# A sparse-attention and feed-forward layer on eight cores: first-group band products one slot later, V emptied by ScalarE, the first head's mod products later

**Trace summary.** How to read it: one execution, slowest core, us unless ns; L and a number is a source line. 1 busy time by engine, 2 the same in 40 slices (tenths; PEclk the granted TensorE clock), 3 DMA queues, 4 the chain that set the end, 5 groups by cost and what they waited for, 6 DMA issues and landing times.

```text
span 2539.4 us, 44152 instructions; the slowest of 8 cores (2529.5 to 2539.4 us)
## 1 busy us (share of the span) xinstructions
PE 2336.4 (92%) x16848; PEld 1279.4 (50%) x16848; DVE 844.0 (33%) x2633; ACT 492.2 (19%) x824; POOL 138.0 (5%) x261
## 2 busy tenths in 40 slices
PE   2467999998999998899999999999999999999999
PEld 2345666666666666544444444444444444444444
DVE  5625666656666666725400100001000010000000
ACT  4402333333333333335300000000000000000000
POOL 1011001000000000100000000000000000000000
PEclk9979999999999999899999999999999999999999
DMA  9977445554544332394345444454544449555530
GB/s 236 234 126 130 89 80 98 104 105 89 97 84 89 56 66 57 78 229 126 75 75 82 70 82 74 76 82 69 83 73 77 81 69 174 114 110 116 116 67 34
DMA packets 60012, 252.09 MB, mean 99 GB/s; under 512 B 7712, under 2 KB 8224, under 8 KB 45472
## 3 DMA queue, kind: packets, MB, share of 16 engines
q0 software_dynamic: 37008, 184.76, 44.1%
q1 hardware_dynamic: 22800, 64.51, 8.0%
HBM read 404.63 MB, written 16.78 MB: 166 GB/s over the span
## 4 chain that ended last, share of the span: by engine, by line
PE 75%; DMA 11%; DVE 7%; issue 3%; ACT 2%; DVEq 0%; SPq 0%; POOL 0%; ACTq 0%; POOLq 0%
PE PS L952 35%; PE PS L968 17%; PE PS L662 7%; PE PS L676 6%; DMA ARENA<-ARENA 5%; PE PS L756 3%; DMA ARENA<-xtok 3%; DMA ARENA<-wmod 2%; PE PS L873 1%; PE PS L843 1%; DMA ARENA<-xoT 1%; DVE ARENA L1345 1%; PE PS L734 1%; DVE ARENA L1173 1%; PE PS L810 1%
## 5 line engine op out<-in xcount | busy, mean ns | idle before, releaser
L952 PE MATMUL PS<-ARENA 128*128 128x512 bf16 x4096 | 884.4, 379 | 3.5 <-DVE ARENA L1455 3.5
L952 PEld LDWEIGHTS PS<-ARENA 128*128 128x128 bf16 x4096 | 400.6, 98 | 487.0 <-issue 4.2
L968 PE MATMUL PS<-ARENA 128*128 128x512 bf16 x2048 | 442.2, 379 | 0.0
L662 PE MATMUL PS<-ARENA 128*128 128x512 bf16 x1440 | 362.1, 399 | 0.3 <-DMA ARENA<-wqkv 0.3
L1455 DVE TENSOR_TENSOR ARENA<-ARENA,PS 128x512 bf16<-128x512 bf16 x128 | 87.8, 687 | 774.1 <-ACT ARENA L1097 774.1
L968 PEld LDWEIGHTS PS<-ARENA 128*128 128x128 bf16 x2048 | 200.4, 98 | 241.6
L676 PE MATMUL PS<-ARENA 128*128 128x128 bf16 x4096 | 255.8, 221 | 12.2 <-DVE ARENA L1227 12.2
L1047 ACT ACTIVATE ARENA<-PS 128x512 bf16<-128x512 f32 x288 | 171.7, 597 | 478.1 <-PE PS L843 469.3
L676 PEld LDWEIGHTS PS<-ARENA 128*128 128x128 bf16 x4096 | 239.7, 99 | 19.5 <-issue 16.4
L1097 ACT ACTIVATE ARENA<-PS 128x512 bf16<-128x512 f32 x128 | 76.3, 597 | 782.6 <-PE PS L952 782.2
L662 PEld LDWEIGHTS PS<-ARENA 128*128 128x128 bf16 x1440 | 138.7, 102 | 148.6 <-issue 26.6
(11 more groups left out here) (114 smaller groups left out, 1286.7 us busy)
## 6 DMA issues: line engine op xcount, KB each, us to landing
ARENA<-wu POOLq DMA_DIRECT2D x64, 1024.0 KB, 9.8
ARENA<-wmod POOLq DMA_DIRECT2D x96, 512.0 KB, 13.8
ARENA<-wl POOLq DMA_DIRECT2D x32, 1024.0 KB, 9.5
ARENA<-wqkv POOLq DMA_DIRECT2D x48, 512.0 KB, 8.0
ARENA<-xtok SPq DMA_DIRECT2D x16, 1024.0 KB, 18.3
ARENA<-ARENA SPq DMA_DIRECT2D x96, 128.0 KB, 4.2
ARENA<-wo POOLq DMA_DIRECT2D x16, 512.0 KB, 24.9
ARENA<-xoT SPq DMA_DIRECT2D x16, 512.0 KB, 14.4
```

Of the source, the lines that this page charges most:

```text
L662: mm = e.matmul(bank(F_BANK[t]), wqkv_sb[:, n % 2, part, dc, :], hT[:, dc, i * 512:(i + 1) * 512], start=(dc == 0), stop=(dc == NDC - 1))
L952: mm = e.matmul(bank(2 * ((k + 2) % 4) + proj), wu_sb[:, hc % 4, proj, dc, :], h2[:, hf, dc, :], start=(dc == 0), stop=(dc == NDC - 1))
L968: mm = e.matmul(bank((2 * dc + hf + 4) % 8), wl_sb[u % 8][:, hl, :], act_at(part * 32 + hl)[:, hf * 512:(hf + 1) * 512], start=(part == 0 ...
```

**Starting point.**

- time, median of 3 runs: 2736.76 us (2548.5 to 2897.83)
- profiled execution, its own time: 2540.97 us
- its span, slowest core: 2539.4 us (cores 2529.5 to 2539.4)
- TensorE busy (matmul): 2336.4 us, 92%
- VectorE busy: 844.0 us, 33%
- ScalarE busy: 492.2 us, 19%
- granted TensorE clock, mean of a core: 0.974 to 0.978
- start and 16 heads, by the time line: about 0 to 1060 us
- VectorE and ScalarE busy in 600 to 700 us: 62.29 and 33.09 us

**Reference program.**

```python
mod = (silu(c) @ wmod).reshape(4, 6, 1, -1)      # sa, ca, ga, sb, cb, gb; ga, gb clamped away from 0
h = layernorm(x) * (1 + ca) + sa
q, k, v = rope(h @ Wq), rope(h @ Wk), h @ Wv;  g = sigmoid(h @ Wg)    # three gates for each head
p_cmp = softmax(q @ mean64(k).T * scale)         # 32 block means;  o_cmp = p_cmp @ mean64(v)
sel   = top_k(p_cmp + 2 * own_block, 8)          # blocks of keys that each query sees
o_slc = softmax(q @ k.T * scale, keys of sel, causal) @ v
o_swa = softmax(q @ k.T * scale, causal, at most 64 back) @ v
x = x + ga * ((o_cmp * g0 + o_slc * g1 + o_swa * g2) @ Wo)
h = layernorm(x) * (1 + cb) + sb
x = x + gb * ((gelu(h @ w_gating[0]) * (h @ w_gating[1])) @ w_linear)
```

**Modification.** The first four band products of a head (W 0 to 3) go from slots 3 and 4 to slot 4, for all heads but the first. All V tiles are emptied by ScalarE with an activation in place of VectorE's copy, and whoever waits for V waits for ScalarE's count. In the start VectorE's list is left with the three ropes of head 0. In head 0 the two mod products (MG) go from slots 3 and 9 to slots 8 and 12, so that slot 3 has the row transposes (T) alone.

```diff
-PV_AT = {3: [("W", 0), ("W", 1)], 4: [("W", 2), ("W", 3)], 5: [("W", 4), ("D", 0), ("D", 1)],
+PV_AT = {4: [("W", 0), ("W", 1), ("W", 2), ("W", 3)], 5: [("W", 4), ("D", 0), ("D", 1)],
          6: [("D", 2), ("D", 3)], 7: [("D", 4)],
          9: [("W", 5), ("W", 6)], 10: [("W", 7), ("W", 8), ("W", 9)],
...
     if h < 12:
-        at[3] = [("MG", h, 0)]
-        at[9] = [("MG", h, 1)]
+        at[3 if h else 8] = [("MG", h, 0)]
+        at[9 if h else 12] = [("MG", h, 1)]
     if h == 0:
-        at[3] = [("T", 0, 0), ("T", 0, 1)] + at[3]
+        at[3] = [("T", 0, 0), ("T", 0, 1)]
...
-ACT_KINDS = ("Q", "K", "VC", "OT", "T", "GT", "SC")
-DVE_KINDS = ("V", "MG", "SC")
+ACT_KINDS = ("Q", "K", "V", "VC", "OT", "T", "GT", "SC")
+DVE_KINDS = ("MG", "SC")
...
-            e.wait_ge(f_evV, DVE_NO[("V", h, 3)])
+            e.wait_ge(f_evA, ACT_NO[("V", h, 3)])
...
+            elif kind == "V":
+                e.activation(V_sb[:, n % 2, 4 * i:4 * i + 4, 0:128],
+                             src.rearrange("p (c d) -> p c d", c=4), AF.Copy).then_inc(f_evA, 1)
...
-            if kind == "V":
-                e.tensor_copy(V_sb[:, n % 2, 4 * i:4 * i + 4, 0:128],
-                              bank(F_BANK[t]).rearrange("p (c d) -> p c d", c=4)
-                              ).then_inc(f_evV, 1)
-            elif kind == "MG":
+            if kind == "MG":
...
-        drain(("V", 0, 0))
-        drain(("V", 0, 1))
-        rope(0, 0)
-        rope(0, 1)
-        drain(("V", 0, 2))
-        rope(0, 2)
-        drain(("V", 0, 3))
+        for i in range(3):
+            rope(0, i)
```

More of the change, by code:

```diff
@@ L744, in wo_tile @@
             if u < 2:
-                e.wait_ge(f_evV, DVE_NO[("V", H - 1, 3)])
+                e.wait_ge(f_evA, ACT_NO[("V", H - 1, 3)])
                 e.wait_ge(f_evA, ACT_NO[("OT", H - 1, 0)])
@@ L851, in pv_band @@
             if p == 0:
-                e.wait_ge(f_evV, DVE_NO[("V", h, 3 if h < H - 1 else 2)])
+                e.wait_ge(f_evA, ACT_NO[("V", h, 3 if h < H - 1 else 2)])
                 if h == 0:
```

**Forecast.** TensorE, 92% busy, bounds the kernel; its waits cap the gain. 12 (V) + 4 (band products) + 8 (first head) + 2 (ropes) - 3 (evacuations) = 23 us, from 2541 to 2548.5 us: 2520 us, 2500 to 2546 in 8 cases of 10.

**After the run.** Change in run time: -1.2%.

| | before | after |
|---|---|---|
| time, median | 2736.76 us ahead of the prediction, 2642.63 us with one more run | 2516.11 us (2513.83 to 2517.19, 4 runs) |
| the two lowest runs of before | 2546.51 and 2548.5 us, profiled execution 2540.97 us | |
| ratio after to before | | 0.9876, 95% interval 0.9852 to 0.9899 |
| span of the profiled execution, slowest core | 2539.4 us | 2515.6 us |

The ratio leaves out the runs of 2736.76 and 2897.83 us, since in other runs of this kernel as long as these (2838.99 and 2901.09 us) the cores of one die show a granted clock of 0.815 to 0.873 and those of the other about 0.974. So the change saves 1.24% (1.01 to 1.48), some 31 us of 2547. The forecast figure, 2520 us, came within 4 us of the measured one. The sum behind it, 23 us, was too small, and several of its parts were not the measured ones.

The account below looks back on a forecast made before the run.

Parts of the forecast that it names:

- The V tile's term: Heads: the fourth V tile's wait for VectorE to empty a bank, 12.2 us in 14 pieces, goes nearly whole; 12 us.
- the ropes' term: Start: ropes that no longer queue behind V on VectorE give 2 us.
- +4 us for the band products: Heads: two short products (0.28 us) slide behind the Q tile that starts the swap chain; at best 4 us over 15 heads.
- -3 us for ScalarE's evacuations: Heads and start: 64 evacuations of 0.6 us on ScalarE may hold up a few exponentials, costing about 3 us.
- its base of about 2543 us: Whole kernel: time counted from the 2541 us of the profiled execution and the 2548.5 of the lowest run.
- That TensorE's waits bound the change, and the dense layers stay: Whole kernel: gain comes from TensorE's own waits, up to about 1060 us; the two dense layers behind stay untouched.
- That the largest wait of the heads, for `combine`, would stay: Heads: second token group's band product, slot 9, keeps its wait for VectorE's combine, 41.9 us in 15 pieces.
- That the first head gives 8 us with its mod products moved: First head: the 4.6 us weight wait, VectorE's 6.80 us idleness and about 1.9 us of slow matmuls go; 8 us.

**Why the forecast time was right and its sum too small.**

The cause of the measured saving, 1.24% or some 31 us, is three queues that no longer stand in TensorE's way. The V tile's copy stood behind the ranking in VectorE's list (13.8 us in 13 heads; another 2.8 us about the last head). The first head's filler and masks stood behind a mod product whose weights had not come (8.6 us). The first ropes stood behind V in the start (3.8 us, and 2.1 in the first head).

The step of the prediction that failed is the pricing of the sum's terms; the mechanism of the three gains that came was right. The V tile's term was put at 12 us, the listed total of that wait, and measured 16 to 20 us; the ropes' term was put at 2 us and measured 3.8 in the start and nearly 6 with the first head. Two more terms were next to nothing: +4 us for the band products, and -3 us for ScalarE's evacuations, which had no row behind it. That these two nearly cancel is luck. So the sum was 8 us too small, and as its base of about 2543 us was 4 us below the 2547 of the runs, the time came within 4 us, which is luck too. And it was put down as a time: beside the median of before that stood on record, 2736.76 us, it amounts to 8% less, over six times what was measured. Step by step:

1. **That TensorE's waits bound the change, and the dense layers stay: right.** Behind the heads the kernel took 1478.6 us before and 1479.3 after; all of the gain lies ahead.
2. **That the largest wait of the heads, for `combine`, would stay: right.** It was 41.9 us and is 44.9. It hangs on a chain that the change does not touch: the swap by DMA, the rope that waits for it, and `combine` behind that rope in VectorE's list.
3. **That two band products sliding behind the Q tile give up to 4 us: not borne out.** With this move alone the kernel took 2542.74 us against 2545.61, ratio 0.9993 (0.9982 to 1.0004), and the wait that it was to shorten was 37.3 us in 13 heads against 37.7. It is the same work between the same two events; an upper bound was put into the sum as if it were an estimate.
4. **That the V tile's wait goes, 12 us: right in mechanism, too small in size.** With V on ScalarE in heads 1 to 15 alone the time fell by 16 to 20 us (ratio 0.9938). The wait itself, 11.8 us in 13 heads, is gone, but the stretch about it, from the score product to the row transposes, shrank by 13.8: in one head from 8.47 to 7.44 us, 1.03 for a listed wait of 0.87. So the row of a wait says less than the gap costs. Another 2.8 us came about the last head: there V's copy had stood ahead of a mask, and without it TensorE's wait for that masked product fell from 2.10 to 1.51 us, behind which the clock no longer fell (in one core 5.70 us of products became 3.98). That the engine does not matter for the wait was shown by leaving V on VectorE and only putting it ahead of the ranking: 16.5 us (ratio 0.9935), with the same 7.44 us.
   The PSUM page of the Trainium skill (PSUM — Partial Sum Buffer, Engine vs sequencer instructions) states that the queues of ScalarE and VectorE are strictly first in, first out; the traces agree, since before the change VectorE's copy of a V tile came right behind a ranking of 4.1 us that it did not need.
5. **That the first head gives 8 us with its mod products moved: right.** That move alone gave 8.6 us (0.9966), the first head 66.9 to 59.6 us. In the profiled cores the 4.6 us of waiting for weights are about half of it; the other half are a bank that VectorE freed late (2.2 us) and filler at half speed (1.9 us), less 0.6 us given back in a later wait.
6. **That the ropes of the start give 2 us once V is out of VectorE's list: too small.** From the first V tile to the first block-mean product the start took 24.2 us before, 20.4 with V on ScalarE everywhere, and 24.3 with V on ScalarE only from the second head on. With the first head (64.9 against 67.0 us in those two kernels) it is nearly 6 us.
7. **That ScalarE's 64 evacuations cost 3 us by holding up exponentials: no such cost was seen.** ScalarE is 34.3 us busier, and TensorE waits 0.3 us more for a scores bank that ScalarE empties, and no more for the exponential that frees the bank of the second row transposes (8.6 against 8.7 us). The wait for `combine`, where late exponentials could show, was 37.1 to 38.9 us in 13 heads with V on ScalarE and 36.1 to 40.1 with V on VectorE. ScalarE had room: before, in one head, it stood idle 1.5 to 2.8 us ahead of each exponential in the slots where V is made.

The sum had 4 + 12 + 8 + 2 - 3 = 23 us. The three parts of the change alone measured 24 (V on ScalarE), 8.6 (mod products) and 2 (band products, not told from 0), 34 us, each with an interval of some 3 to 5 us either way, and all together 31 (26 to 38). The parts add up within that.

**The base.** The forecast counted from the low end of before, 2541 to 2548.5 us, and that was the right base: the runs of before beside the experiments had a median of 2545.61 us. Beside the median of 2736.76 us in the table of before, however, the same 2520 us reads as a saving of 8%, which no term of the sum stood for. Measured was 1.24%. A forecast on a scattered base should state its ratio beside its time.

What stays open: some 3 us of the 17.0 that heads 1 to 13 lost, between the second group's band product and the score product, which may be scatter; and why the mod weights of the first head are waited for less (2.87 against 4.05 us) when the ropes of the start come sooner.

**What to carry to other kernels.**

Look at what stands ahead of a short evacuation in its engine's list: a 0.7 us copy behind a 4 us ranking costs the producer a gap in each round, and moving it ahead in the same list was worth about as much in these heads as moving it to another engine (16.5 us against 16 to 20). Work that waits for a late load does not belong in the stage where everything else is ready; its cost is more than its wait, as all that is behind it in order waits too. The listed time of a wait can be less than what its removal gives (11.8 us listed, 13.8 us gained about it). Before a term goes into a sum, see whether the bound it removes is the one that ends last: the same work moved between two fixed events gave nothing.

**What the runs showed of the hardware.**

One evacuation of 128x512 from PSUM took 596 ns on ScalarE and 684 ns on VectorE, in means of 64 (lines L1011 after and L1227 before):

```profile
L1011 ACT ACTIVATE ARENA<-PS 128x512 bf16<-128x512 f32 x64 | 38.1, 596 | 38.4 <-PE PS L676 36.6
...
L1227 DVE CAST ARENA<-PS 128x512 bf16<-128x512 f32 x64 | 43.8, 684 | 42.6 <-PE PS L676 42.6
```

The Trainium skill's page on VectorE (VectorE: DVE Perf Modes, Specifications) has ScalarE sitting closer to PSUM than VectorE; the trace agrees in that ScalarE took 88 ns less for this shape, and no run here shows that nearness is the reason.

Not every wait costs clock. Stretches of one head of before (us, busy of PE, PEld, DVE, ACT and POOL, granted clock, DMA share, GB/s):

```profile
662.00:686.00 24.00, 24.00 (x208) 13.80 (x207) 11.77 (x50) 9.40 (x17) 3.72 (x7) 1.00 0.95 170
686.00:691.00 5.00, 1.21 (x11) 0.55 (x10) 4.67 (x25) 1.20 (x2) 0.00 (x0) 0.83 0.09 31
691.00:696.00 5.00, 5.00 (x43) 2.24 (x42) 4.69 (x14) 0.00 (x0) 0.53 (x1) 0.50 0.46 70
696.00:705.00 9.00, 9.00 (x138) 8.06 (x137) 5.17 (x18) 3.58 (x6) 0.00 (x0) 0.99 0.24 52
...
656.00:660.00 4.00, 2.88 (x46) 2.65 (x47) 2.79 (x9) 1.17 (x2) 0.00 (x0) 1.00 0.00 0
```

In the five microseconds behind TensorE's wait of 3.79 us for `combine` the granted clock is 0.50, the lower level of 1.2 GHz, and back at 0.99 from 696 on; behind the V tile's 0.87 us it stays at 1.00, the level of 2.4 GHz. So the V wait cost its gap and little more, and the wait for `combine`, which this change left, costs its 3.79 us and some 2 us of slow products after it in that head (4.00 us for nine that take 2.10 elsewhere). In the last head's stage, behind TensorE's wait of 2.10 us for a masked product, the clock fell on 5 of 8 cores of before (0.80 over the next 8.5 us of the profiled one); behind 1.51 us, after, it fell on none.
